# Q and K of a cross-attention kernel projected in pieces of two heads, each head's scores in its own rows of the array

## What was changed

The weights of Q and K are laid out on the host so that a piece holds two heads, the one at rows 0 to 39 and the other at rows 64 to 103 of the result; 320 columns become four pieces (KW = 416 columns, and QW = 440 with M's columns in the free rows 48 to 63 and 112 to 127 of the last piece). Q is projected in pieces (2, 3) and (0, 1), K in (0, 1) and (2, 3), with a plain copy out of PSUM instead of the masked ones. A head's token scores are a matmul of their own, of 40 rows, that takes part only in its half of the array's rows; heads of even number go to one PSUM bank, odd ones to the other, and the order of heads in the probabilities, values and normalizing follows.

```diff
+HALF = 64
+QK = HALF + D
+HP = HEADS // 2
+QL = (HP - 1) * QK
+QW = QL + 128
+KW = HP * QK
...
-            v.tensor_tensor(wq[:, :, HID:QW].rearrange("p c (h t) -> p c h t", h=HEADS),
-                            wca_t[:].unsqueeze(2).broadcast_to([XP, XC, HEADS, T]),
-                            masks[:, 0], ALU.mult).then_inc(wq_split, 1)
+            for e in range(2):
+                at = QL + HALF * e + M_AT
+                v.tensor_tensor(wq[:, :, at:at + MH].rearrange("p c (h t) -> p c h t", t=T),
+                                wca_t[:].unsqueeze(2).broadcast_to([XP, XC, HP, T]),
+                                masks[:, 0, :, HP * e:HP * e + HP, :], ALU.mult) \
+                    .then_inc(wq_split, 1)
...
                 elif name == "QM":
-                    ins = copy(qT[0:KL, par, 2, :], src[0:KL, 0:2 * S], SCALE)
+                    ins = copy(qT[:, par, 2:4, :], src.rearrange("p (c n) -> p c n", c=2), SCALE)
...
-                if name == "KT01":
-                    for j in range(3):
-                        for c in range(2):
-                            ins = v.tensor_scalar(
-                                k_blocks[:, c, j],
-                                src[0:KC, c * 2 * KEYS:(c + 1) * 2 * KEYS]
-                                    .rearrange("p (b k) -> p b k", b=2),
-                                hmask[:, 0, j, 0:1], None, ALU.mult)
-                elif name == "KT2":
-                    for j in range(2):
-                        ins = v.tensor_scalar(
-                            k_last[:, par, j],
-                            src[0:KL, 0:2 * KEYS].rearrange("p (b k) -> p b k", b=2),
-                            hmask[0:KL, 0, j, 0:1], None, ALU.mult)
+                if name in ("KT01", "KT2"):
+                    dst = kT01[:] if name == "KT01" else kT23[:, par]
+                    ins = copy(dst.rearrange("p c b k -> p (c b k)"), src[0:QK, 0:4 * KEYS])
...
-                    for i, q in enumerate((2,) if name == "QM" else (0, 1)):
-                        rows = KL if q == 2 else KC
+                    for i, q in enumerate((2, 3) if name == "QM" else (0, 1)):
+                        rows = 128 if name == "QM" else QK
                         last = passes(dst[0:rows, i * 2 * S:(i + 1) * 2 * S], X_PASSES,
-                                      lambda w, half, c: wq_r[:, w, Q_CHUNKS[q]],
+                                      lambda w, half, c: wq_r[:, w, QK * q:QK * q + rows],
                                       lambda w, half, c: xT_r[half][:, c, :])
...
-                    for i, k in enumerate((0, 1) if name == "KT01" else (2,)):
-                        rows = KL if k == 2 else KC
-                        last = passes(dst[0:rows, i * 2 * KEYS:(i + 1) * 2 * KEYS], C_PASSES,
-                                      lambda w, half, c: wk_r[:, w, Q_CHUNKS[k]],
+                    for i, k in enumerate((0, 1) if name == "KT01" else (2, 3)):
+                        last = passes(dst[0:QK, i * 2 * KEYS:(i + 1) * 2 * KEYS], C_PASSES,
+                                      lambda w, half, c: wk_r[:, w, QK * k:QK * k + QK],
                                       lambda w, half, c: ctxT_r[half][:, c, :]
                                       .rearrange("p (b k) -> p b k", b=2)[:, :, 0:KEYS])
...
-                for half, runs in enumerate((((0, 0, 3), (1, 0, 1)), ((1, 1, 2), (2, 0, 2)))):
-                    col = 0
-                    for c, j, heads in runs:
-                        width, rows = heads * KEYS, KL if c == 2 else KC
-                        keys = k_last[:, at.par] if c == 2 else k_blocks[:, c]
-                        last = mm(scores[half][:, col:col + width], qT[0:rows, at.par, c, tok],
-                                  keys[:, j:j + heads, b, :],
-                                  start=True, stop=True)
-                        col += width
-                    last.then_inc(scored, 1)
+                for c in range(HP):
+                    keys = kT01[:, c, b, :] if c < 2 else kT23[:, at.par, c - 2, b, :]
+                    for e in range(2):
+                        rows = slice(HALF * e, HALF * e + D)
+                        ins = mm(scores[e][:, c * KEYS:(c + 1) * KEYS], qT[rows, at.par, c, tok],
+                                 keys[rows], start=True, stop=True)
+                        if c == HP - 1:
+                            ins.then_inc(scored, 1)
```

More of the change, by code:

```diff
@@ L28 @@
 CP = 2
[L30 to L33, removed]
+HALF = 64
+QK = HALF + D
+HP = HEADS // 2
+MH = HT // 2
+M_AT = 2 * HALF - MH - HALF
+QL = (HP - 1) * QK
+QW = QL + 128
+KW = HP * QK
 M_PART = [0, 0, 0, 1, 1, 2]
@@ L150, in attention @@
         wq = sb("wq", [XP, XC, QW])
-        wk = sb("wk", [XP, CP, QW])
+        wk = sb("wk", [XP, CP, KW])
         wv = sb("wv", [XP, CP, HID])
@@ L159, in attention @@
         wq_r = sb("wq_r", [XP, 2 * XC - 1, QW], F32R)
-        wk_r = sb("wk_r", [XP, 2 * CP - 1, QW], F32R)
+        wk_r = sb("wk_r", [XP, 2 * CP - 1, KW], F32R)
         wv_r = sb("wv_r", [XP, 2 * CP - 1, HID], F32R)
@@ L192, in attention @@
         ctxT_r = [sb(f"ctxT_r{i}", [XP, CP, 2 * S], F32R) for i in range(2)]
-        qT = sb("qT", [KC, 2, NC, 2 * S])
-        k_blocks = sb("k_blocks", [KC, 2, 3, 2, KEYS])
-        k_last = sb("k_last", [KL, 2, 2, 2, KEYS])
+        qT = sb("qT", [128, 2, HP, 2 * S])
+        kT01 = sb("kT01", [QK, 2, 2, KEYS])
+        kT23 = sb("kT23", [QK, 2, 2, 2, KEYS])
         v_sb = sb("v_sb", [S, 2, 2, HID])
@@ L341, in _ @@
             sp.dma_start(caT[:], ca_cols).then_inc(loaded_caT, 16)
-            sp.dma_start(wk[:, :, 0:HID], Wk).then_inc(loaded_wk, 16)
+            sp.dma_start(wk[:], Wk).then_inc(loaded_wk, 16)
             sp.dma_start(wv[:], Wv).then_inc(loaded_wv, 16)
@@ L425, in _ @@
             gp.memset(m_stack[:, :, 4:8, MAX_COL + 3:MAX_COL + 6], 1.0).then_inc(made, 1)
-            gp.memset(wk[:, :, HID:QW], 0.0).then_inc(zeroed, 1)
             gp.memset(zeros[:], 0.0).then_inc(zeroed, 1)
@@ L512, in piece @@
                 return bank_a[bank]
-            act.dma_start(wq[:, :, 0:HID], Wq).then_inc(loaded_wq, 16)
+            act.dma_start(wq[:], Wq).then_inc(loaded_wq, 16)
             act.dma_start(masks[:].rearrange("p l c h t -> p (l c h t)"), masks_in) \
@@ L526, in high_weight @@
                 copy(parts[:, 0:full + 1], w[:]).then_inc(w_high, 1)
-            act.wait_ge(zeroed, 1)
             act.wait_ge(loaded_wk, 16)
@@ L549, in front @@
                 if name == "MT":
-                    ins = copy(m[:, :].rearrange("k (b n) -> k b n", b=2),
-                               src[:, 0:2 * KL].rearrange("k (b n) -> k b n", b=2)[:, :, HID - QC:KL])
+                    ins = copy(m[:, :].rearrange("k (n m) -> k n m", m=MH),
+                               src[:, 0:2 * S].rearrange("k (n m) -> k n m", m=HALF)[:, :, M_AT:])
                 elif name == "XG":
@@ L555, in front @@
                 elif name == "QT01":
-                    ins = copy(qT[:, par, 0:2, :], src[0:KC, :].rearrange("p (c n) -> p c n", c=2),
-                               SCALE)
+                    ins = copy(qT[0:QK, par, 0:2, :],
+                               src[0:QK, :].rearrange("p (c n) -> p c n", c=2), SCALE)
                 elif name == "QM":
-                    ins = copy(qT[0:KL, par, 2, :], src[0:KL, 0:2 * S], SCALE)
+                    ins = copy(qT[:, par, 2:4, :], src.rearrange("p (c n) -> p c n", c=2), SCALE)
                 ins.then_inc(a_drained, 1)
@@ L695, in _ @@
             dve.wait_ge(loaded_own, 32)
-            v.tensor_tensor(wq[:, :, HID:QW].rearrange("p c (h t) -> p c h t", h=HEADS),
-                            wca_t[:].unsqueeze(2).broadcast_to([XP, XC, HEADS, T]),
-                            masks[:, 0], ALU.mult).then_inc(wq_split, 1)
-            dve.wait_ge(wq_split, 1)
             dve.wait_ge(loaded_wq, 16)
+            for e in range(2):
[4 more added lines that the diff above has]
+                    .then_inc(wq_split, 1)
+            dve.wait_ge(wq_split, 2)
             copy(wq_r[:, 0:XC], wq[:]).then_inc(wq_split, 1)
-            dve.wait_ge(wq_split, 2)
+            dve.wait_ge(wq_split, 3)
             v.tensor_tensor(wq_r[:, XC:], wq[:, 0:XC - 1], wq_r[:, 0:XC - 1], ALU.subtract) \
@@ L847, in norm @@
                 dve.wait_ge(inverted, n + 1)
-                v.tensor_tensor(hs[:, k - 2, 0:HID].rearrange("q (h d) -> q h d", h=HEADS),
-                                src[:, 0:HID].rearrange("q (h d) -> q h d", h=HEADS),
-                                recip[:, k % 2, :].unsqueeze(2).broadcast_to([S, HEADS, D]),
+                v.tensor_tensor(hs[:, k - 2, 0:HID].rearrange("q (c e d) -> q e c d", e=2, d=D),
+                                src[:, 0:HID].rearrange("q (c e d) -> q e c d", e=2, d=D),
+                                recip[:, k % 2, :].rearrange("q (e c) -> q e c", e=2).unsqueeze(3)
+                                    .broadcast_to([S, 2, HP, D]),
```

(26 more changed lines are left out.)

## What the kernel has to compute

```python
# x: (16, 128, 320), ctx: (16, 128, 192); 8 heads of 40; T = 4 tokens at the end of ctx
enc, ca = ctx[:, :124], ctx[:, 124:]
hs = mha(x @ Wq, enc @ Wk, enc @ Wv)                 # the token scores: q of a head . k of a head
ca_q1 = einsum('btc,th->bch', ca, Wq_ca)[:, indices] # 128 of 192 channels picked
ca_hs1 = mha(ca_q1, x, x)
hs2 = mha(ca_hs1 @ Wq, ca @ Wk_ca, ca @ Wv_ca)
out = (hs + hs2) @ Wout + b_out + x
# mha: softmax(q k^T / sqrt(40)) v, per head
```

## Where the time went without the edit

| what | before |
|---|---|
| time, median of 3 runs | 267.45 us (266.13 to 268.84) |
| the profiled execution | 268.76 us, span 265.3 us |
| PE busy | 232.4 us, 88% |
| PEld (weight loads) busy | 213.7 us, 81% |
| DVE busy | 200.0 us, 75% |
| ACT busy | 113.4 us, 43% |
| chain that ended last | PE 62%, DVE 22%, issue 5%, DMA 4% |
| masked copies of K, L773, 120x248 | x48, 468 ns each |
| plain PSUM copy by DVE, L681, 124x512 f32 | x32, 683 ns each |
| load of `wq` | 480.0 KB, 4.5 us |

### One profiled run, no edit

How to read it: one execution, slowest core, us unless ns; L and a number is a source line. 1 busy time by engine, 2 the same in 40 slices (tenths; PEclk the granted TensorE clock), 3 DMA queues, 4 the chain that set the end, 5 groups by cost and what they waited for, 6 DMA issues and landing times.

```text
span 265.3 us, 5668 instructions
## 1 busy us (share of the span) xinstructions
PE 232.4 (88%) x1770; PEld 213.7 (81%) x1770; DVE 200.0 (75%) x547; ACT 113.4 (43%) x406; POOL 53.1 (20%) x135
## 2 busy tenths in 40 slices
PE   0289879999759998999899989998999899989984
PEld 0279777889648997899689978997899789987983
DVE  2774958779825898789686889788978887887683
ACT  3225633352405273517434733563445345424451
POOL 3140080033200332033300350035003500300000
PEclk9999977999959999999799999999999999999999
DMA  7993122017921410052005100520052003000101
GB/s 227 252 244 135 15 56 89 2 56 161 195 42 49 153 56 2 27 175 57 0 25 173 56 0 21 171 61 0 0 161 92 0 0 99 0 0 2 49 0 49
DMA packets 12180, 19.59 MB, mean 74 GB/s; under 512 B 1462, under 2 KB 8470, under 8 KB 12166
## 3 DMA queue, kind: packets, MB, share of 16 engines
q1 hardware_dynamic: 11343, 18.30, 25.2%
q10 hardware_dynamic: 823, 1.11, 1.5%
HBM read 14.17 MB, written 2.62 MB: 63 GB/s over the span
## 4 chain that ended last, share of the span: by engine, by line
PE 62%; DVE 22%; issue 5%; DMA 4%; SPq 4%; ACT 1%; DVEq 1%; ACTq 0%; POOL 0%
PE scores L1197 11%; PE bank_d L1222 10%; PE bank_d L1278 7%; PE bank_a L1049 6%; PE bank_d L1049 5%; SPq L396 4%; DVE k_blocks L773 4%; PE turned L1185 3%; DVE neg_max L793 3%; PE turned L1044 3%; PE bank_d L1225 3%; PE bank_d L1093 2%; DMA wca_t<-in_Wq_ca 2%; DMA vw_stack<-vw_part 2%; DVE ca_less L681 2%
## 5 line engine op out<-in xcount | busy, mean ns | idle before, releaser
L611 ACT ACTIVATE probs<-scores,neg_max 128x124 f32<-128x124 f32 x128 | 44.6, 376 | 12.1 <-DVE neg_max L793 12.1
L793 DVE TENSOR_REDUCE neg_max<-scores 128x4 f32<-128x512 f32 (+1 forms) x64 | 41.2, 674 | 3.0 <-PE scores L1169 1.4
L1049 PE MATMUL bank_a<-xT_r,wq_r 128*120 128x256 f32 (+1 forms) x192 | 29.1, 305 | 11.8 <-DVE xT_r L708 11.8
L600 ACT ACTIVATE probsT<-turned 128x512 f32<-128x512 f32 x32 | 17.4, 594 | 42.9 <-PE turned L1185 42.9
L1049 PEld LDWEIGHTS bank_a<-xT_r,wq_r 128*120 128x120 f32 (+1 forms) x192 | 25.8, 196 | 11.9 <-issue 11.7
L1222 PEld LDWEIGHTS bank_d<-xg,probsT 128*128 128x128 f32 x256 | 30.9, 195 | 2.8 <-issue 2.7
L1222 PE MATMUL bank_d<-xg,probsT 128*128 128x33 f32 x256 | 30.6, 275 | 2.5 <-ACT probsT L600 2.5
L1225 PE MATMUL bank_d<-v_sb,probsT 124*128 124x40 f32 x256 | 31.3, 278 | 0.0
L1225 PEld LDWEIGHTS bank_d<-v_sb,probsT 124*128 124x128 f32 x256 | 30.7, 192 | 0.0
L611 ACT ACTIVATION_READ_ACCUMULATOR probs<-scores,neg_max 128x1 f32 x128 | 28.0, 218 | 0.0
L1197 PE MATMUL scores<-k_blocks,qT 120*128 120x372 f32 (+2 forms) x96 | 23.8, 384 | 0.0
(11 more groups left out here) (128 smaller groups left out, 403.9 us busy)
## 6 DMA issues: line engine op xcount, KB each, us to landing
xT<-in_x_cols SPq DMA_DIRECT2D x8, 384.0 KB, 3.7
x_h<-in_x_heads SPq DMA_DIRECT2D x8, 360.0 KB, 3.5
x_sb<-in_x SPq DMA_DIRECT2D x8, 320.0 KB, 3.2
vw_stack<-vw_part SPq DMA_DIRECT2D x16, 160.0 KB, 4.7
out<-out_sb SPq DMA_DIRECT2D x16, 160.0 KB, 1.8
ctxT<-in_ctx_cols SPq DMA_DIRECT2D x8, 256.0 KB, 3.9
wqT<-in_WqT ACTq DMA_DIRECT2D x1, 506.2 KB, 7.9
wq<-in_Wq ACTq DMA_DIRECT2D x1, 480.0 KB, 4.5
```

Of the source, the lines that this page charges most:

```text
L600: nc.scalar.activation(probsT[:, 4 * half:4 * half + 4, :], turned[half].rearrange("k (h q) -> k h q", h=4), ACT.Exp) \
L611: last = nc.scalar.activation(probs[:, h, 0:keys], scores[half][:, k * keys:(k + 1) * keys], ACT.Exp, bias=neg_max[:, h:h + 1], accum_out= ...
L793: v.tensor_reduce(neg_max[:, 4 * half:4 * half + 4], scores[half][:, 0:4 * keys].rearrange("q (h k) -> q h k", h=4), AX.X, ALU.max, negate ...
L1049: ins = mm(dst, stationary(w, half, c), moving(w, half, c), start=first and i == 0, stop=last and i == len(steps) - 1)
```

## A guess before measuring

TensorE was taken to bound the kernel, busy 29.70 of 31.00 us. Seven pairs at -0.6 us (-4.2), a last-pair gain of 1.5 and a prologue cost of 1.5 to 2 gave about -4: 264 us, 259 to 276 holding it 8 times in 10.

## Measured

Run time went up by 3.9%.

The changed kernel takes 278.77 us (median of 10 runs, 276.45 to 283.14) against 267.54 us of the kernel before in the same sessions: the ratio is 1.0388, with a 95% interval of 1.0344 to 1.0432. The medians differ by 11.2 us. The ratio puts the cost of the change at 10.4 us, since it leaves out the executions at a lower mean granted clock than the rest of their kernel (four of these ten of the changed kernel, 0.920 against 0.926 to 0.936; in a later session 5 of 19 of the kernel before, 0.943 to 0.949 against 0.967). The profiled execution took 279.97 us, with a span of 276.5 us.

A forecast was written before the change was run, and what follows sets the result against it.

The forecast's parts named there:

- The row tiles overlap, 1.5 us less per pair.: Token scores: weight load and matmul of a piece's two heads overlap, 0.95 us against 1.69 per sequence; slightly likelier than not.
- Eight and five matmuls more, 1.6 us per pair.: Projections: Q's tail gains eight matmuls, 1.01 us, K's tail five, 0.57 us; +1.6 us per pair on TensorE's path, seven times.
- VectorE's shorter string takes 0.5 us of waiting away, the longer K tail 0.2 us.: Plain K copies save VectorE 2 us, TensorE's stacked-maxima wait 0.5 us per pair; longer K tail covers 0.2; together -0.7.
- the forecast had -0.6: Sum per pair if the tiles overlap: 1.6 - 0.7 - 1.5 = -0.6 us, seven times -4.2.
- The last pair gives 1.5 us; the prologue costs 1.5 to 2.: Last pair, without projections, gains 1.5 us; the prologue's wider load, splits and projections cost 1.5 to 2 us.
- The other side named: Tiles do not overlap, weight loads running one by one: +0.9 us per pair, prologue 2, 276 us; slower by over 1%: 0.33.

## Review

### Why the prediction was wrong

**The outcome.** The forecast was 264 us, 4 us less than before, with 276 us as the upper edge; measured were 278.77 us, 11.2 us more. The main cause is TensorE's granted clock. In the changed kernel one middle pair ran for 10.2 us at 1.2 GHz and took 32.55 us instead of 27.76, and the last pair had another such stretch of 10.2 us; beyond the first two pairs the kernel before had one of 3.4 us. With a few spare matmuls in TensorE's waits, which leave the length of a pair as it is (27.77 us), the changed kernel took 270.13 us, and the kernel before with the same filling 266.17 us. So 4.0 us of the 11.2 are the change's own work and what is left at half clock in the first two pairs; 7.3 us are clock (6.4 us if counted from the 10.4 us by which the ratio puts the kernel behind). The clock alone doesn't excuse the forecast: with the waits filled the change still costs 4.0 us where a gain of 4 us was forecast.

**The clock was not in the sum at all.** That is the step that failed most. The forecast priced every term at full clock, although the kernel before itself had about 17 us at half clock (near 36, 73 and 129 us), and a mean clock of 0.967. TensorE had two short waits around the head of each pair, 0.50 and 0.81 us, in both kernels, and every stretch in pairs 3 to 7 began within 1 us of the end of the second; that of pair 2 lay in most kernels at a wait of over 3 us for a DMA. Spare matmuls of some 1.3 us in the first pair moved the stretch from the sixth pair to the fourth, with alike content. The Trainium skill, "TensorE: Matmul & The Clock Gate", Part 1, says that the gate follows how busy the array has been recently, passes only half or all pulses, and hits the same kernel differently with its phase when the kernel starts. This case's rows agree: 0.50 inside the stretches and 1.00 outside them, and a stretch that a shift moves. What stays open is why, from the third pair on, the profiled executions of the changed kernel have long stretches and that of the kernel before only a short one: its period (27.76 against 27.17 us), its many short matmuls and the fewer rows that they use all differ, and no run separates them. The runs show that from the third pair on the waits are needed for the stretches (filled, they are gone in both kernels, while the 17.0 and 13.7 us of the first two pairs stay), and that the order of the heads alone (row tiles not alternating), which also lengthens a pair, put a stretch into every middle pair; the rule by which a pair is chosen was not found.

**"The row tiles overlap, 1.5 us less per pair."** The mechanism was right, the size too large. The sixteen records take 1.09 us where eight took 1.69; with the same records in an order without overlap they took 1.63 us. The estimate had been 0.95 us. The gain is 1.2 us per pair for the two sequences. The Trainium skill, "TensorE: Matmul & The Clock Gate", Part 3, gives a pack of tiles the time of one matmul and some 4 ns for each further one, by which two tiles would halve the 1.63 us to an estimated 0.8 us. The trace has 1.09 us, a factor of 1.5: here the measurement decides.

**"Eight and five matmuls more, 1.6 us per pair."** Right: the tail of Q took 1.97 against 1.01 us, and that of K 1.13 against 0.57 us. Alone, on the kernel before with filled waits, they lengthened the pair from 27.20 to 28.63 us.

**"VectorE's shorter string takes 0.5 us of waiting away, the longer K tail 0.2 us."** This failed: the wait for the stacked maxima was 2.5 us over five times before and after. The masked copies stood ahead of it on VectorE, but they did not set it. What sets it begins only when TensorE has finished the product with the probabilities of the third unit: normalizing 0.49 us, two copies, two maxima of 1.29 us together, the split. VectorE reached that point earlier and stood idle: its idle time ahead of the copies of the turned probabilities grew from 1.7 to 6.3 us over the kernel. Its 1.6 us per pair were worth nothing. That the chain before went through the masked copies only because two paths were nearly equal there is argued from the two chains, not tried by a run.

**Two small terms were missing.** The first matmul with all rows behind the row tiles came to 0.34 us from 0.15 after the one sequence's scores. After the other's it is the turning of M, which came to 0.37 us from 0.19; that its piece has 128 rows now explains little of it, since a turning of 128 rows elsewhere in the same kernel takes 0.22 us. So each return from the row tiles to the full array shows some 0.15 to 0.2 us in the chain, also with the heads in the other order (0.34 and 0.37 us). So the sum at full clock is 0.96 + 0.56 - 1.2 + 0.2 + 0.2 = about +0.7 us per pair against +0.6 measured, where the forecast had -0.6.

**"The last pair gives 1.5 us; the prologue costs 1.5 to 2."** With filled waits the last pair took 26.54 us against 26.72, so 0.2 us: in the changed kernel the path there runs through VectorE and ScalarE (two rows of exponentials of 2.9 us each), where in the kernel before it ran through TensorE. That the interleaved heads finish the first half of the scores no sooner would fit this, but no run tries it. The work up to the first pair took 30.1 against 31.6 us, so the extra cost is not to be seen; nor is the 1.4 us a gain that is shown, as the kernel before with nothing but spare work or repeated projections took between 30.1 and 32.0 us for it.

**The other side named** was no overlap, at 276 us. The time came out there and beyond it, but by another way: the overlap was there, and most of the loss came from the clock.

### What to carry to other kernels

Before pricing a change of a kernel bound by TensorE, list the stretches of the profile below full clock and the short waits that precede them: the two stretches of 10 us at half clock cost 4.8 and 3.7 us here, and the whole change cost 4.0 us with the waits filled; spare work of some 1.3 us, done once, was enough to move one by two pairs. Compare two variants also with their short waits filled by spare matmuls, or the comparison may measure the clock. A VectorE step that stands in the chain is only worth what the next-longest path leaves, so look where the following string could start at the earliest.

### What was unexpected of the hardware

Spare work made the kernel faster: 78 more records brought 278.77 us down to 270.13 us, with the mean clock from 0.931 to 0.968. Waits of only 0.50 and 0.81 us, with TensorE busy for 26.45 of 27.76 us of a pair, were enough to stand ahead of 10 us at half clock. Two row tiles of 40 rows in float32 overlap to a factor of 1.5 (1.63 to 1.09 us for sixteen records), and not of 2, while the first matmul with all rows behind them came to 0.34 us in the chain instead of 0.15 us, and the turning behind the other sequence's tiles to 0.37 us where one of the same size elsewhere takes 0.22 us.
